# Squares of the attention scores kept in their PSUM banks and masked from there

## The chip, the cores and the metric

The kernel runs on one NeuronCore of one Trainium2 chip. The metric is the device time of one execution in microseconds, the median of several runs. Five engines work beside each other, each with its own queue: TensorE (PE, matrix products into PSUM), VectorE (DVE), ScalarE (ACT), GpSimd (POOL) and SyncE (SP, here only DMA issues). They are ordered by semaphores that the kernel counts by hand.

## The reference, cut to what matters

One layer of a small language model on 8 sequences of 256 tokens with 128 features: byte and n-gram embeddings (six gathers of table rows per token) with an encoding product, then attention, then eight experts with top-1024 selection. The change touches the attention. Its feature map is the Taylor expansion of exp to second order:

```python
def taylor_feature_map(x):
    off = x[..., _IU] * x[..., _JU]
    diag = x * x
    return jnp.concatenate([jnp.ones_like(x[..., :1]), x / _RRD, diag / (_RD * _R2), off / _RD], axis=-1)
...
q = taylor_feature_map(q)
k = taylor_feature_map(k)
kv = k[..., None, :] * v[..., :, None]
kv_cum = jnp.cumsum(kv, axis=2)
num = jnp.einsum('bhtf,bhtdf->bhtd', q, kv_cum)
k_cum = jnp.cumsum(k, axis=2)
den = jnp.einsum('bhtf,bhtf->bht', q, k_cum)[..., None] + EPS
y = num / den
```

The product of two feature vectors is 1 + s/4 + (s/4)^2/2, with s the score q.k. The kernel computes it as ((s/4 + 1)^2 + 1)/2, with causal masking; the factor 1/2 falls out in the division.

## The kernel before

The 16 tiles of 128 tokens are worked as 8 sequences of two tiles. For sequence n, POOL gathers 12 blocks of table rows (6 n-gram lengths, 2 tiles; `gather`, line 388) by indirect DMA into one of two row buffers in `arena`. PE sums them (`sum_rows`, L1061), encodes (`encode`), transposes (`transpose_x`) and projects (`project`). Then for each half of the heads (`odd` = 0, 1), `scores` (L1091) multiplies k by q for four heads into PSUM banks 4 to 7, 3 x 128 columns of each bank. A group g of 0 to 3 is two heads, that is two banks: 4 and 5 for even g, 6 and 7 for odd g. Groups 0 and 1 belong to the first half of the heads, 2 and 3 to the second.

For each group ACT squares (`square`, L462) the two banks into `probs`, a region of `arena` in SBUF, and DVE masks them there (`weigh`, L765): one instruction (L769) adds 1 to 2 x 256 columns and multiplies them by the triangular mask `tri`, a second (L774) adds 1 to the remaining 2 x 128 columns, which need no mask. PE then multiplies `probs` by the values (`attend`, L1110).

All queues are written out by hand, one `body(n)` per engine and sequence. PE's is: scores(n, 0), sum_rows(n+1), transpose_x2(n-2), transpose_o(n-1), encode(n+1), scores(n, 1), router(n-2), transpose_y(n-1), attend(n, 0), output_project(n-1), transpose_x(n+1), project(n+1), attend(n, 1). ACT's has square(n, 0) and (n, 1) first, then copies, square(n, 2), the root for the next sequence's normalisation, two copies, square(n, 3), and more copies. DVE's has weigh(n, 0) and (n, 1), in the last two sequences the low parts of weights (`low_weights`, L753, L755), then `divide(n-1)`, moments, `low_part(n-2)` (L802) and normalisation of n+1, then weigh(n, 2) and (n, 3), and the second normalisation.

The first expert products are woven into the last two sequences. `hidden(0, 0)` stands in PE's body(6) ahead of attend(6, 0) and writes banks 4 and 5; `hidden(0, 1)` (banks 0 to 3) and `hidden(0, 2)` (4 and 5) stand in body(7). ACT runs gelu(0, 0) (L571) right after square(6, 3), with the copy of `xn_t` (L477) for sequence 7 queued behind it. `output(0, 0)` writes banks 6 and 7. After the sequences come 16 units of expert products, where PE has work nearly all the time.

The semaphores in play: `s_mm` (scores in the banks), `sq_ready` (a group squared, counted 4 per sequence), `p_ready` (two counts per masked group), `o_mm` (an `attend` done).

Of the kernel before, what the change touches and what calls it, by code (L numbers as in the profile page):

```python
# [23 lines left out]
ALU = mybir.AluOpType  # L24
ACT = mybir.ActivationFunctionType
# [6 lines left out]
P = 128  # L32
D = 128
BATCH, SEQ = 8, 256
# [34 lines left out]
def lm_layer(nc, windows, x_flat, table, gates, byte_emb_t, enc_byte_t, enc_ngram_t, b_enc,  # L69
             wq_t, wk_t, wv_t, wo_t, w_router, w1, b1_t, w2, b2_t, out):  # L70
    ctx = ExitStack()
    with ctx:
# [111 lines left out]
        def carve(cols):  # L184
            place[0] += cols
            return arena[:, place[0] - cols:place[0]]

        rows = carve(2 * HALVES * NG * D).rearrange("p (b c d) -> p b c d", b=2, c=HALVES * NG)
        probs = carve(HEADS * 3 * P).rearrange("p (g j t) -> p g j t", g=HEADS // 2, j=2)
# [6 lines left out]
        psum = ctx.enter_context(nc.psum_tensor("psum", [P, 8, 512], F32))  # L196
# [36 lines left out]
        def sem_set(*names):  # L233
            return {n: sem(n) for n in names}

        s = sem_set(

            "in_windows", "in_xbc", "in_gates", "in_enc", "in_wqkv", "in_wo", "in_ffn",

            "masks", "pool_chain", "dve_chain", "gate_exp", "diags", "table_mm",  # L240
            "table_ready", "index_ready",

            "search_masks",
            "onehot_ready", "sums_mm", "sums_ready", "h_mm", "front_chain", "stats_ready",
# [206 lines left out]
        def _(act):  # L451
# [8 lines left out]
                nc.scalar.activation(mean_t[:], ps_sums, ACT.Copy).then_inc(s["sums_ready"], 1)  # L460

            def square(n, i):  # L462
                if n:
                    act.wait_ge(s["o_mm"], 2 * (n - 1) + i // 2 + 1)
                act.wait_ge(s["s_mm"], 2 * n + i // 2 + 1)
                nc.scalar.activation(probs[:, i, :, :], psum[:, 4 + 2 * (i % 2):6 + 2 * (i % 2), 0:3 * P],  # L466
                                     ACT.Square, bias=1.0, scale=0.25).then_inc(s["sq_ready"], 1)

            def root(n, k, ready, done):
                act.wait_ge(s[ready], n + 1)  # L470
# [62 lines left out]
            def body(n):  # L533
                square(n, 0)
                square(n, 1)
                if n + 1 < BATCH:
                    copy_sums(n + 1)
                if n >= 2:
                    x2_copies(n - 2)
                square(n, 2)  # L540
                if n + 1 < BATCH:
                    root(n + 1, 0, "stats_ready", "std_ready")
                if n >= 2:
                    log_copy(n - 2)
                if n:
                    yt_copy(n - 1)
                square(n, 3)
                if n + 2 == BATCH:
                    act.wait_ge(s["in_ffn"], 48)
                    gelu(0, 0)  # L550
                if n + 1 < BATCH:
                    xt_copy(n + 1)
                if 0 < n <= LATE:
                    root(n - 1, 1, "stats2_ready", "std2_ready")
                if n + 1 < BATCH:
                    qk_copies(n + 1)
                    if n + 2 == BATCH:
                        high_hidden(0, 0)
                else:
                    gelu(0, 1)  # L560
                    high_hidden(0, 1)
                o_copy(n)
# [82 lines left out]
        def _(dve):  # L645
            V = nc.vector
# [118 lines left out]
            def weigh(n, g):  # L765

                dve.wait_ge(s["sq_ready"], 4 * n + g + 1)
                d = probs[:, g, :, 0:2 * P]
                V.scalar_tensor_tensor(  # L769
                    out=d, in0=d, scalar=1.0,  # L770
                    in1=tri[:].rearrange("p a q -> p (a q)").unsqueeze(1).to_broadcast([P, 2, 2 * P]),
                    op0=ALU.add, op1=ALU.mult).then_inc(s["p_ready"], 1)
                o = probs[:, g, :, 2 * P:3 * P]
                V.tensor_scalar(o, o, 1.0, None, ALU.add).then_inc(s["p_ready"], 1)  # L774

            def divide(n):

# [40 lines left out]
            def body(n):  # L818
                front = Chain("front_chain", 3 * (n + 1))
                tail = tail_chain(n - 1)  # L820
                weigh(n, 0)
                weigh(n, 1)
                if n >= BATCH - 2:
                    low_weights(n - (BATCH - 2))
                if n:
                    divide(n - 1)
                if n + 1 < BATCH:
                    front_moments(n + 1, front)
                if n >= 2:
                    low_part(n - 2)  # L830
                if n + 1 < BATCH:
                    front_normalise(n + 1, front)
                else:
                    low_hidden(0, 0)
                weigh(n, 2)
                weigh(n, 3)
                if n:
                    tail_moments(n - 1, tail)
                    tail_normalise(n - 1, tail)
                if n + 2 < BATCH:  # L840
                    onehots(n + 2)
                if n >= 2:
                    maximum(n - 2)
                if n + 1 < BATCH:
                    values(n + 1)
# [196 lines left out]
        def _(pe):  # L1042
            mm = nc.tensor.matmul

            def half(a):
                return slice(a * P, (a + 1) * P)
# [44 lines left out]
            def scores(n, odd):  # L1091

                pe.wait_ge(s["qk_ready"], 3 * n + 2 + odd)
                if 4 * n + 2 * odd:
                    pe.wait_ge(s["sq_ready"], 4 * n + 2 * odd)
                if n + 1 == BATCH and not odd:
                    pe.wait_ge(s["hid_ready"], 1)
                for second in range(2):
                    for j in range(4):
                        row = slice(32 * j, 32 * j + 32)  # L1100
                        q, k = qk[row, n % 2, 0, :], qk[row, n % 2, 1 + odd, :]
                        bank = psum[:, 4 + j, :]
                        if second:
                            ins = mm(bank[:, P:2 * P], k[:, half(1)], q[:, half(1)], start=True, stop=True)  # L1104
                        else:
                            mm(bank.rearrange("p (x q) -> p x q", q=P)[:, 0:3:2, :], k[:, half(0)], q,
                               start=True, stop=True)
                ins.then_inc(s["s_mm"], 1)
# [58 lines left out]
            def products(o, wh, wl, xh, xl, first, last):  # L1167

                mm(o, wh, xh, start=first, stop=False)  # L1169
                mm(o, wl, xh, start=False, stop=False)  # L1170
                return mm(o, wh, xl, start=False, stop=last)  # L1171

            def hidden(u, f):

                e, c = UNIT_ORDER[u]
                g = u * FT + f
                if c == 0 and f == 0:
                    pe.wait_ge(s["w1_split"], e + 1)
                if g == 0:
                    pe.wait_ge(s["sq_ready"], 4 * (BATCH - 2) + 3)  # L1180
                if g == 1:
                    pe.wait_ge(s["v_ready"], BATCH)
                    pe.wait_ge(s["qk_ready"], 3 * BATCH)
                if g == 2:
                    pe.wait_ge(s["sq_ready"], 4 * (BATCH - 1) + 3)
                if u in (0, PARTS) and f == 0:
                    pe.wait_ge(s["xlo_ready"], (c + 1) * BATCH // PARTS)
                if g >= 2:
                    pe.wait_ge(s["hid_ready"], g - 1)
                for a in range(2):  # L1190
                    t = slice(c * UNIT + a * CHUNK, c * UNIT + (a + 1) * CHUNK)
                    ins = products(ps_hid[g % 2][:, a * CHUNK:(a + 1) * CHUNK],
                                   w1_hi[:, e % 2, half(f)], w1_lo[:, e % 2, half(f)],
                                   x_hi[:, t], x_lo[:, t], True, True)
                ins.then_inc(s["hid_mm"], 1)

            def output(u, f):

                e = UNIT_ORDER[u][0]
                pe.wait_ge(s["low_ready"], u * FT + f + 1)  # L1200
                if u == 0 and f == 0:
                    pe.wait_ge(s["sq_ready"], 4 * BATCH)
                if UNIT_ORDER[u][1] == 0 and f == 0:
                    pe.wait_ge(s["w2_split"], e + 1)
                if u and f == 0:
                    pe.wait_ge(s["o_taken"], u)
                for a in range(2):
                    t = slice(a * CHUNK, (a + 1) * CHUNK)
                    ins = products(ps_out[:, t], w2_hi[:, e % 2, f, :], w2_lo[:, e % 2, f, :],
                                   hid_hi[:, f, t], hid_lo[:, f, t], f == 0, f == FT - 1)  # L1210
                    if u == UNITS - 1 and f == FT - 1:
                        ins.then_inc(s["last_half"], 1)
                if not (u == UNITS - 1 and f == FT - 1):
                    ins.then_inc(s["oe_mm"], 1)
# [189 lines left out]
```

## Time and profile before

| | us |
|---|---|
| median of 3 runs | 348.28 (347.09 to 348.88) |
| the profiled execution | 351.28 |
| its span, first to last instruction | 349.5 |
| PE busy | 293.3 (84%) |
| DVE busy | 240.1 (69%) |
| ACT busy | 214.6 (61%) |
| POOL busy | 123.4 (35%) |
| mean granted TensorE clock, of full speed | 0.96 |

The profiled execution is one of several and lies 3.0 us above the median. Busy shares are averages over two very different stages: up to about 130 us the embedding and the attention, sequence by sequence, after 158 us the experts, and between them the last two sequences mixed with the first expert products. The chain of work that ended last says which engine set the time in each.

### The profile page before, as it was taken

To read this page: it belongs to the slowest core of one execution; us is meant where nothing else is said; L and a number is where in the kernel's file an instruction comes from. 1 tells how busy PE (TensorE), PEld (TensorE's weight loads), DVE (VectorE), ACT (ScalarE), POOL (GpSimd) and SP (SyncE) were. 2 spreads that over 40 slices of the span, in tenths; PEclk is the share of its full clock that TensorE was granted. 3 is DMA by queue.
4 is the path that set the end of the run, shared out by engine and by line. 5 is a ranking of instruction groups with operands and counts; after the bars stand their busy time and mean duration, and the time that the engine had idled before them with its cause. 6 is when DMAs were issued, how large, how long until landed. Compare 5 with 4: busy or idle time off the path is not lost.

```text
span 349.5 us, 5047 instructions
## 1 busy us (share of the span) xinstructions
PE 293.3 (84%) x1781; PEld 229.0 (66%) x1781; DVE 240.1 (69%) x640; ACT 214.6 (61%) x285; POOL 123.4 (35%) x148
## 2 busy tenths in 40 slices
PE   0067667689778759869999999999999999999994
PEld 0066456567566547637688767877887787778872
DVE  5813336376737754575757888987667898898876
ACT  1223243435515333746798879888897887877770
POOL 7777777777777770000000213003021040400000
PEclk9998899989989996969999999999999999999999
DMA  6522211122212130020000020202565150300003
GB/s 135 174 53 53 54 45 49 50 55 53 55 52 54 48 79 26 3 61 2 0 2 0 1 60 2 60 2 62 212 276 164 44 214 2 120 1 0 2 27 93
DMA packets 13690, 21.35 MB, mean 61 GB/s; under 512 B 2849, under 2 KB 10018, under 8 KB 12578
## 3 DMA queue, kind: packets, MB, share of 16 engines
q1 hardware_dynamic: 10594, 14.74, 12.7%
q0 software_dynamic: 3072, 6.30, 7.1%
q8 instruction: 14, 0.23, 0.3%
q14 instruction: 10, 0.08, 0.1%
HBM read 19.92 MB, written 1.11 MB: 60 GB/s over the span
## 4 chain that ended last, share of the span: by engine, by line
PE 45%; POOL 27%; DVE 11%; issue 11%; ACT 3%; DMA 2%; ACTq 0%; DVEq 0%
POOL arena L388 27%; PE psum L1169 14%; PE psum L1171 13%; PE psum L1170 13%; DVE hid_lo L851 3%; DVE hits L892 3%; ACT hid_hi L579 1%; DMA arena<-in_table,index 1%; PE psum L1165 1%; DVE part L941 1%; DVE acc L955 1%; PE psum L1123 1%; DMA win_i<-in_windows 1%; DVE base L888 0%; PE psum L1149 0%
## 5 line engine op out<-in xcount | busy, mean ns | idle before, releaser
L388 POOL DMA_INDIRECT arena<-in_table,index x96 | 94.9, 988 | 29.7 <-issue 28.6
L851 DVE TENSOR_TENSOR hid_lo<-hid,hid_hi 128x1024 fp32r<-128x1024 f32 x64 | 80.4, 1259 | 18.5 <-ACT hid_hi L579 18.0
L571 ACT ACTIVATE hid<-psum,b 128x1024 f32<-128x1024 f32 x64 | 71.3, 1114 | 22.2 <-PE psum L1171 21.8
L579 ACT ACTIVATE hid_hi<-hid 128x1024 fp32r<-128x1024 f32 x64 | 67.9, 1060 | 1.7
L1169 PE MATMUL psum<-hid_hi,w_hi 128*128 128x512 f32 x128 | 52.1, 407 | 2.1 <-DVE hid_lo L851 1.1
L1169 PE MATMUL psum<-x_hi,w_hi 128*128 128x512 f32 x128 | 51.7, 404 | 0.0
L1170 PE MATMUL psum<-x_hi,w_lo 128*128 128x512 f32 x128 | 50.3, 393 | 0.0
L1171 PE MATMUL psum<-x_lo,w_hi 128*128 128x512 f32 x128 | 50.2, 392 | 0.0
L1171 PE MATMUL psum<-hid_lo,w_hi 128*128 128x512 f32 x128 | 50.1, 391 | 0.0
L1061 PE MATMUL psum<-arena 128*128 128x128 f32 x192 | 29.6, 305 | 24.4 <-DMA arena<-in_table,index 24.4
L1170 PE MATMUL psum<-hid_hi,w_lo 128*128 128x512 f32 x128 | 49.9, 390 | 0.0
L413 POOL TENSOR_TENSOR w_lo<-w_in,w_hi 128x512 fp32r<-128x512 f32 x6 | 10.4, 1733 | 110.6 <-ACT w_hi L518 110.6
L1061 PEld LDWEIGHTS psum<-arena 128*128 128x128 f32 x192 | 25.3, 207 | 28.0 <-DMA arena<-in_table,index 18.5
L466 ACT ACTIVATE arena<-psum 128x768 f32<-128x768 f32 x32 | 24.9, 807 | 21.6 <-PE psum L1104 18.9
L1169 PEld LDWEIGHTS psum<-hid_hi,w_hi 128*128 128x128 f32 x128 | 24.0, 187 | 11.5 <-issue 4.3
L769 DVE SCALAR_TENSOR_TENSOR arena<-arena,tri 128x512 f32<-128x512 f32 x32 | 21.9, 685 | 10.7 <-ACT arena L466 10.7
L1169 PEld LDWEIGHTS psum<-x_hi,w_hi 128*128 128x128 f32 x128 | 24.4, 190 | 5.4 <-issue 0.6
L1171 PEld LDWEIGHTS psum<-x_lo,w_hi 128*128 128x128 f32 x128 | 24.3, 190 | 5.3
L1171 PEld LDWEIGHTS psum<-hid_lo,w_hi 128*128 128x128 f32 x128 | 24.0, 188 | 5.3
L1170 PEld LDWEIGHTS psum<-x_hi,w_lo 128*128 128x128 f32 x128 | 24.4, 190 | 4.7
L1170 PEld LDWEIGHTS psum<-hid_hi,w_lo 128*128 128x128 f32 x128 | 24.1, 188 | 4.3
L460 ACT ACTIVATE mean_t<-psum 128x256 f32<-128x256 f32 x8 | 3.1, 384 | 36.6 <-PE psum L1061 36.6
(167 smaller groups left out, 407.0 us busy)
## 6 DMA issues: line engine op xcount, KB each, us to landing
w_bc<-weights_scratch SPq DMA_DIRECT2D x8, 1024.0 KB, 5.8
w_in<-in_w SPq DMA_DIRECT2D x16, 256.0 KB, 3.1
arena<-in_table,index POOLq DMA_INDIRECT x96, 2.6
out<-w_bc SPq DMA_DIRECT2D x4, 256.0 KB, 2.3
w_bc<-in_x_flat SPq DMA_DIRECT2D x1, 512.0 KB, 5.7
win_i<-in_windows SPq DMA_DIRECT2D x1, 64.0 KB, 2.0
encb<-in_enc_byte_t SPq DMA_DIRECT2D x1, 64.0 KB
encn<-in_enc_ngram_t SPq DMA_DIRECT2D x1, 64.0 KB
```

The source lines that it names most:

```text
L388: nc.gpsimd.indirect_dma_start(rows[:, n % 2, a * NG + k, :], None, table, bass.IndirectOffsetOnAxis(ap=index[:, n * HALVES + a, k:k + 1], ...
L413: nc.gpsimd.tensor_tensor(w1_lo[:, par, :], w1_in[:, par, :], w1_hi[:, par, :].bitcast(F32), ALU.subtract)\
L466: nc.scalar.activation(probs[:, i, :, :], psum[:, 4 + 2 * (i % 2):6 + 2 * (i % 2), 0:3 * P], ACT.Square, bias=1.0, scale=0.25).then_inc(s[ ...
L571: nc.scalar.activation(hid[:, g % HID_SLOTS, :], ps_hid[g % 2], ACT.Gelu, bias=b1[:, UNIT_ORDER[u][0], f:f + 1]).then_inc(s["hid_ready"], 1)
L579: nc.scalar.activation(hid_hi[:, f, :], hid[:, g % HID_SLOTS, :], ACT.Copy)\
L769: V.scalar_tensor_tensor(out=d, in0=d, scalar=1.0, in1=tri[:].rearrange("p a q -> p (a q)").unsqueeze(1).to_broadcast([P, 2, 2 * P]), op0= ...
L851: V.tensor_tensor(hid_lo[:, f, :], hid[:, g % HID_SLOTS, :], hid_hi[:, f, :].bitcast(F32), ALU.subtract).then_inc(s["low_ready"], 1)
L892: last = V.tensor_scalar(hits[:, j, :], key[:], cand[:, j + 1:j + 2].bitcast(F32), None, ALU.is_ge, ALU.add, accum_out=cnt[:, j:j + 1])
L1061: ins = mm(ps_sums[:, half(a)], rows[:, n % 2, a * NG + k, :], gate_diag[:, a, k, :], start=k == 0, stop=k == NG - 1)
L1169: mm(o, wh, xh, start=first, stop=False)
L1170: mm(o, wl, xh, start=False, stop=False)
L1171: return mm(o, wh, xl, start=False, stop=last)
```

## The change

The squares no longer go to `probs`. ACT writes them back over the scores, in the same two PSUM banks. DVE's masking reads the banks and writes `probs`: the masked and the unmasked part each by one instruction as before, with another source. ACT's wait for `attend` of the previous sequence (it guarded `probs`) moves to DVE, which is now the engine that overwrites it. PE must not write the banks until DVE has read them, so five waits of PE go from `sq_ready` (square done) to `p_ready` (masking done): in `scores`, in the first and third `hidden`, and in the first `output`.

```diff
             def square(n, i):
-                if n:
-                    act.wait_ge(s["o_mm"], 2 * (n - 1) + i // 2 + 1)
                 act.wait_ge(s["s_mm"], 2 * n + i // 2 + 1)
-                nc.scalar.activation(probs[:, i, :, :], psum[:, 4 + 2 * (i % 2):6 + 2 * (i % 2), 0:3 * P],
-                                     ACT.Square, bias=1.0, scale=0.25).then_inc(s["sq_ready"], 1)
+                sq = psum[:, 4 + 2 * (i % 2):6 + 2 * (i % 2), 0:3 * P]
+                nc.scalar.activation(sq, sq, ACT.Square, bias=1.0, scale=0.25).then_inc(s["sq_ready"], 1)
...
             def weigh(n, g):
 
                 dve.wait_ge(s["sq_ready"], 4 * n + g + 1)
-                d = probs[:, g, :, 0:2 * P]
+                if n:
+                    dve.wait_ge(s["o_mm"], 2 * (n - 1) + g // 2 + 1)
+                sq = psum[:, 4 + 2 * (g % 2):6 + 2 * (g % 2), 0:3 * P]
                 V.scalar_tensor_tensor(
-                    out=d, in0=d, scalar=1.0,
+                    out=probs[:, g, :, 0:2 * P], in0=sq[:, :, 0:2 * P], scalar=1.0,
                     in1=tri[:].rearrange("p a q -> p (a q)").unsqueeze(1).to_broadcast([P, 2, 2 * P]),
                     op0=ALU.add, op1=ALU.mult).then_inc(s["p_ready"], 1)
-                o = probs[:, g, :, 2 * P:3 * P]
-                V.tensor_scalar(o, o, 1.0, None, ALU.add).then_inc(s["p_ready"], 1)
+                V.tensor_scalar(probs[:, g, :, 2 * P:3 * P], sq[:, :, 2 * P:3 * P], 1.0, None, ALU.add)\
+                    .then_inc(s["p_ready"], 1)
...
                 if 4 * n + 2 * odd:
-                    pe.wait_ge(s["sq_ready"], 4 * n + 2 * odd)
+                    pe.wait_ge(s["p_ready"], 2 * (4 * n + 2 * odd))
...
                 if g == 0:
-                    pe.wait_ge(s["sq_ready"], 4 * (BATCH - 2) + 3)
+                    pe.wait_ge(s["p_ready"], 2 * (4 * (BATCH - 2) + 3))
...
                 if g == 2:
-                    pe.wait_ge(s["sq_ready"], 4 * (BATCH - 1) + 3)
+                    pe.wait_ge(s["p_ready"], 2 * (4 * (BATCH - 1) + 3))
...
                 if u == 0 and f == 0:
-                    pe.wait_ge(s["sq_ready"], 4 * BATCH)
+                    pe.wait_ge(s["p_ready"], 2 * 4 * BATCH)
```

## Rows read from the trace of the kernel before

**Rows 1.** The page: the chain that ended last, by engine, by line.
```profile
PE 45%; POOL 27%; DVE 11%; issue 11%; ACT 3%; DMA 2%; ACTq 0%; DVEq 0%
POOL arena L388 27%; PE psum L1169 14%; PE psum L1171 13%; PE psum L1170 13%; DVE hid_lo L851 3%; DVE hits L892 3%; ACT hid_hi L579 1%; DMA arena<-in_table,index 1%; PE psum L1165 1%; DVE part L941 1%; DVE acc L955 1%; PE psum L1123 1%; DMA win_i<-in_windows 1%; DVE base L888 0%; PE psum L1149 0%
```

**Rows 2.** The chain in order of time (start, duration, what), and timeline at 127.38.
```profile
4.86 1.21 POOL arena L388
...
127.38 3.53 DMA arena<-in_table,index
...
127.38 1.30 POOL L388 DMA_INDIRECT arena<-in_table,index  x1 [0.30 <-issue]
```

**Rows 3.** Line 388 alone: its durations, then length, busy (count), clock, DMA.
```profile
L388 POOL DMA_INDIRECT arena<-in_table,index x96: 940/944/1668, 4.9 to 127.4; - x96
...
4.80:128.70 123.90, 94.88 (x96) 0.94 0.25 65
```

**Rows 4.** Timeline around 44 us: start, duration, engine, line, operation, shapes.
```profile
43.88 0.68 DVE L769 SCALAR_TENSOR_TENSOR arena<-arena,tri 128x512 f32<-128x512 f32 x1
43.92 1.67 POOL L388 DMA_INDIRECT arena<-in_table,index  x1 [0.31 <-issue]
44.48 0.28 DVE L774 TENSOR_SCALAR arena<-arena 128x256 f32<-128x256 f32 x1
```

**Rows 5.** Timeline around 109.5 us, POOL and DVE.
```profile
109.21 0.95 POOL L388 DMA_INDIRECT arena<-in_table,index  x1 [0.31 <-issue]
...
109.64 0.62 DVE L731 TENSOR_SCALAR xn<-h,mv,rstd 128x128 f32<-128x128 f32 x2
```

**Rows 6.** DVE's groups by shape: count, busy us, mean ns, idle before.
```profile
L741 DVE COPY h<-psum 128x256 f32<-128x256 f32 x8 | 3.3, 418 | 0.0
...
L941 DVE SCALAR_TENSOR_TENSOR part<-psum,b,w_bc 128x512 f32<-128x512 f32 x2 | 1.5, 748 | 0.2 <-PE psum L1171 0.2
```

**Rows 7.** Timeline of 136 to 142 us, behind the last gather.
```profile
136.88 0.81 ACT L466 ACTIVATE arena<-psum 128x768 f32<-128x768 f32 x1 [3.59 <-PE psum L1104]
...
137.79 0.47 PE L1169 MATMUL psum<-x_hi,w_hi 128*128 128x512 f32 x1
...
138.73 0.68 DVE L769 SCALAR_TENSOR_TENSOR arena<-arena,tri 128x512 f32<-128x512 f32 x1
...
139.33 0.28 DVE L774 TENSOR_SCALAR arena<-arena 128x256 f32<-128x256 f32 x1
...
139.49 1.28 ACT L571 ACT_TABLE_LOAD   x1 [0.50 <-PE psum L1171]
...
140.79 1.11 ACT L571 ACTIVATE hid<-psum,b 128x1024 f32<-128x1024 f32 x1
...
141.80 0.38 ACT L477 ACTIVATE xn_t<-psum 128x256 f32<-128x256 f32 x1
```

**Rows 8.** The chain in order of time, from the squares of sequence 7 on.
```profile
145.81 0.84 ACT arena L466
...
147.57 0.60 DVE arena L769
148.18 0.20 DVE arena L774
...
150.41 0.34 DVE x_lo L802
...
150.88 1.01 PE psum L1165 x2
```

**Rows 9.** Timeline at 147.6 us: scores(7, 1).
```profile
147.63 0.71 PE L1106 MATMUL psum<-qk 32*128 32x256 f32 x8
```

**Rows 10.** Stretches: length, busy of PE, PEld, DVE, ACT, POOL (count), clock, DMA, GB/s.
```profile
137.10:147.30 10.20, 9.03 (x82) 6.39 (x81) 5.78 (x19) 8.47 (x15) 0.73 (x1) 1.00 0.01 2
147.30:150.70 3.40, 1.26 (x20) 0.88 (x18) 3.33 (x11) 1.47 (x4) 0.00 (x0) 1.00 0.08 12
150.70:157.60 6.90, 6.15 (x29) 3.76 (x30) 4.20 (x12) 3.52 (x5) 0.31 (x1) 0.51 0.24 71
```

## The prediction

> **What bounds the kernel now.** I read three views, in this order. First the page's summary of the chain that ended last: POOL holds 27% of the span, all of it line 388, the indirect gathers, and PE 45% [rows 1]. Then the chain in order of time: from 4.86 us to 128.68 us it is nothing but gathers, each after about 0.3 us of issue, and then, from the last one's start, 3.53 us until it has landed [rows 2, 4]. So for the first 129 us every sequence's attention work only fills time between gathers. Whatever changes there on PE, ACT or DVE is free, unless it changes the gathers themselves. Behind 130.9 us the chain runs through PE, ACT and DVE with hardly a pause, and from about 158 us on it is mostly PE. A microsecond moved in the last gather's landing moves the end.
>
> **Part 1: the gathers.** They take 94.88 us, 96 of them, with a median of 0.944 [rows 3]. 82 take 0.94 to 0.95 us; with 0.944 for all, the sum would be 90.62, so 4.26 us are stretch. The first gather (1.21) runs beside the hash arithmetic and the last (1.30, [rows 2]) beside the two weight subtractions of lines 753 and 755; 0.26 and 0.35 us of stretch are theirs and stay. The other 12 (the first takes 1.05 at 33.84, the last 1.06 at 126.02) hold 3.65 us, and each of these 12 overlaps the masking step of lines 769 and 774. One of them shows the pattern: the gather issued at 43.92 takes 1.67 us, with L769 starting at 43.88 and L774 at 44.48 [rows 4]. Both of these DVE instructions now read and write the buffer in SBUF; L769 reads the mask `tri` from SBUF too. Other DVE work of the same kind as L774 does not do this: at 109.64 two L731 instructions, SBUF to SBUF, lie across a gather that takes 0.95 [rows 5]. So I hold L769 with two inputs from SBUF responsible, most likely, with L774 as the helper. The change takes one of L769's two SBUF inputs and L774's only one away and reads them from PSUM. I take the whole 3.65 us as gain; the bounds are 0 (the stretch comes from something that stays, such as the writes or `tri`) and 3.65.
>
> The Trainium skill's page "SBUF — State Buffer", section "Who interferes with whom", says that a DVE instruction with two SBUF inputs contends with a GpSimd instruction that reads SBUF, that a two-port perf mode takes the shared port pair for the whole instruction, and that one with at most one SBUF input outside those modes does not contend. By that page the whole stretch goes, as I take it. The page infers that descriptor generation is held through the write interface, by which L774 and not L769 would be the culprit; both lose the property, so the sum is the same.
>
> **Part 2: the cost of one masking pair.** L774 takes 0.28 us undisturbed. The nearest row for 128x256 from PSUM is the copy of line 741, 0.418: +0.13. For L769 the nearest is L941 on 512 elements from PSUM, 0.748 against 0.68: +0.07 [rows 4, 6]. So +0.20 us per pair, bounds 0 to +0.3. Of the 32 pairs 26 lie in the stretch where the gathers set the pace, and these hide them. Without that cover they would cost 5.2 us. What counts are the few behind it.
>
> The page "VectorE: DVE Perf Modes", section "Why PSUM operands drop a tier", speaks against the change: an fp32 operand in PSUM holds an instruction at one element per cycle, where SBUF allows two. Its cycle table (58 cycles fixed from SBUF, 120 from PSUM) gives, as an estimate of that page, +0.26 us for the pair. The sum would be 0.2 us worse.
>
> The squares (L466) now write to PSUM. No row shows ACT writing there; they take 0.81 us for 768 elements [rows 7] and I take no change, bounds -0.1 and +0.1 each, three of them on the path below: -0.3 to +0.3.
>
> **Part 3: the waits that only change place.** ACT no longer waits for `o_mm` before a square; DVE does before the masking. PE issues both `attend`s of a sequence ahead of the next one's `scores`, so whoever has waited for the scores has waited for `o_mm` already. Worth nothing on either engine.
>
> **Part 4: the banks are held longer.** PE waited for the square, now it waits for the masking behind it. In `scores(n, 0)` the masked groups were already needed by `attend` ahead of it; in `scores(n, 1)` up to n = 6 the gathers' landing lies between. Two places are behind the last gather.
>
> *hidden(0, 0)*, the first expert product, uses banks 4 and 5. Before, it waited for square(6, 2), which ends at 137.69, and starts at 137.79. Now it waits for the masking of that group, which on DVE is queued behind the normalisation of sequence 7 (it needs the root that ACT does after that square): L769 at 138.73, L774 from 139.33 to 139.61. With +0.20 that is 139.81, and 0.10 to the start: 139.91, a delay of 2.12 us [rows 7]. Queued behind it on PE are attend(6, 0), output_project(5), transpose_x(7) and project(7). On ACT the gelu waits for it, with its table load (139.49, 1.28) and 1.11 us, and the copy of xn_t (141.80), on which project(7) and scores(7) wait, is queued behind that gelu. There is no gap between them: table load, gelu, copy follow within 0.1 us [rows 7]. So the 2.12 us reach the copy in full and the chain after it. This is the largest loss.
>
> *scores(7, 1)* started at 147.63 [rows 9], after the transposes ahead of it. Now it waits for the masking of group 1 of sequence 7 (148.18 plus 0.28 in the old timing, plus 0.4), 1.2 us later relative to the chain. It is covered: the chain goes from that masking through DVE's weight subtractions, division and x_lo to the router at 150.88 [rows 8], 2.4 us, in which PE has nothing else; the scores take 1.0 us of it and the square after them 0.8, and DVE asks for that square only behind x_lo. Without this cover it would cost 1.2. What isn't covered: the two masking pairs of sequence 7 themselves stand on the chain on DVE, +0.40 us [rows 8].
>
> output(0, 0) stands behind attend(7, 1), which needs every masking anyway, and hidden(0, 2) behind the router, two transposes, attend(7, 0) and an output projection, while the masking it asks for is DVE's next work behind x_lo: nothing.
>
> **The sum.** -3.65 + 2.12 + 0.40 = -1.13 us. Against the profiled execution (351.28, of which the span is 349.5 and 1.78 lie around it) that is 350.15. The median of the other runs is 3.0 us lower, 348.28; I put the same difference there: 347.15, or 347.2.
>
> **Rivals.**
> 1. *The gathers don't get shorter* (slower). The stretch belongs to `tri` or to the writes, or DVE's longer instructions meet as many gathers. Then only the losses are left: 348.28 + 2.52 = 350.8. For it: the mask read and the writes stay in SBUF, and some overlaps stretch a gather by only 0.03 to 0.1. Against: L731's SBUF writes do nothing [rows 5]. It is slower by over 0.5% once less than 0.8 (2.52 - 1.74) of the 3.65 us comes back. Chance 0.15.
> 2. *The clock.* The new wait leaves PE idle for about 2.1 us before 139.9. The granted clock had fallen after two such places: PE busy 1.26 of 3.4 us from 147.3, then 0.51 of full speed (the 1.2 GHz level) for the next 6.9 us [rows 10]. If it falls here too, the rest of hidden(0, 0) runs at 1.2 instead of 2.4 GHz, +0.7 us, and what follows it is half covered by the gelu; up to +1.5 in all, +1.1 in the middle: 348.3. Against: there was more PE work around this place, 9.03 of 10.2 us at full clock [rows 10]. Chance 0.2.
> 3. *The delay of hidden(0, 0) is given back* by work that waits later for something else (for instance weights or PE's own backlog from 158 us on): 348.28 - 3.65 + 0.4 = 345.0. Against: the chain shows no wait of 2 us behind it except those that shift with it. Chance 0.1.
> 4. Forecast, 347.2, with its own range 346.2 to 348.3 by the bounds of the pairs and squares: 0.55.
>
> **How the numbers follow.** The range takes the forecast, rival 2 and most of rival 3, and stretches toward rival 1, for the scatter of the runs too (347.09 to 348.88): 345.0 to 350.0. A measurement of this kernel can tell about 0.5%, 1.74 us, from no change. Faster than 346.5: rival 3 and a third of the forecast, 0.30. Slower than 350.0: rival 1 and the tail of rival 2, 0.17. Within: 0.53.
>
> **What the new profile would show.** Gathers: 96 in about 91.3 us, the last one ending near 125.0, none beside the masking over 0.96. L774 near 0.42, L769 near 0.75. hidden(0, 0) starting about 2.1 us after PE's transposes before it, released by DVE's L774. The copy of xn_t some 1.5 us earlier than now in absolute time (3.65 less 2.12), the router of sequence 5 some 1.1 earlier, and that difference to the end. I am wrong if gathers still take over 93 us, if PE doesn't wait at hidden(0, 0), or if the granted clock between 140 and 145 us is below 1.

## The result, and the profile after

Median of 20 runs each: 346.15 us with the change (343.41 to 347.80), 348.51 before (345.85 to 352.48). The ratio is 0.9934, 95% interval 0.9908 to 0.996, that is 2.3 us faster (1.4 to 3.2). The forecast was 1.1 us faster, 347.2, in a range of 345.0 to 350.0. In all ratios here, runs more than 1.5% above the fastest of their kernel are left out (5 of 12 of e2, 4 of 12 of e9, the profiled one among them, 1 of 12 of e7), while each median is over all runs.

A second measurement of the same two kernels (e11, below) gave the ratio 0.9872 (0.9815 to 0.9929), 4.5 us faster. Both intervals say faster, and they overlap from 2.5 to 3.2 us; by the medians it is 2.4 and 3.2.

The profiled execution took 343.68 us, with a span of 341.9, 7.6 us less than the profiled one before. More than half of that difference is the clock's (5.3 us, worked out below).

The page of the changed kernel, engines and granted clock in 40 slices, the chain by engine and the groups of gathers and squares:

```profile
span 341.9 us, 5047 instructions
...
PE 286.6 (84%) x1781; PEld 224.6 (66%) x1781; DVE 243.6 (71%) x640; ACT 213.9 (63%) x285; POOL 119.8 (35%) x148
...
PEclk9998999898999999999999999999999999999998
...
PE 44%; POOL 27%; DVE 12%; issue 12%; ACT 3%; DMA 1%; DVEq 0%; ACTq 0%
...
L388 POOL DMA_INDIRECT arena<-in_table,index x96 | 90.9, 946 | 29.8 <-issue 28.7
...
L465 ACT ACTIVATE psum<-psum 128x768 f32<-128x768 f32 x32 | 24.7, 795 | 19.1 <-PE psum L1104 19.1
```

The chain looks as before [rows 1]. But the 96 gathers now take 90.9 us, where they took 94.9 [rows 3]. POOL got faster, though no POOL instruction was changed.

Line 388 alone, from the first gather to the last (length, busy, clock, DMA):

```profile
4.80:124.80 120.00, 90.86 (x96) 0.96 0.26 67
```

The chain in order of time at the last gather (start, duration, what), against [rows 2]:

```profile
122.50 0.95 POOL arena L388
123.44 0.30 issue
123.75 2.60 DMA arena<-in_table,index
126.34 0.04 issue
126.39 0.71 PE psum L1061 x4
```

The last gather ends at 124.69 (before: 128.68), and PE starts on its rows at 126.39 (before: 130.95). So 4.0 us come from the gathers and another 0.6 from the landing: 1.70 us from the last gather's end to PE's start, before 2.27.

DVE's masking pair by shape (busy, mean ns, idle before), against [rows 4, 6]:

```profile
L769 DVE SCALAR_TENSOR_TENSOR arena<-psum,tri 128x512 f32<-128x512 f32 x32 | 21.9, 684 | 9.1 <-ACT psum L465 9.1
...
L773 DVE TENSOR_SCALAR arena<-psum 128x256 f32<-128x256 f32 x32 | 13.3, 416 | 0.0
```

The second instruction costs 0.13 us more than its undisturbed 0.28; the first costs nothing more. ACT's squares are 12 ns shorter (795 against 807).

The timeline behind the last gather, against [rows 7]:

```profile
129.66 0.80 ACT L465 ACTIVATE psum<-psum 128x768 f32<-128x768 f32 x1 [1.59 <-PE psum L1104]
...
131.51 0.68 DVE L769 SCALAR_TENSOR_TENSOR arena<-psum,tri 128x512 f32<-128x512 f32 x1
132.11 0.41 DVE L773 TENSOR_SCALAR arena<-psum 128x256 f32<-128x256 f32 x1
...
132.63 0.47 PE L1169 MATMUL psum<-x_hi,w_hi 128*128 128x512 f32 x1 [2.13 <-issue]
...
134.34 1.28 ACT L569 ACT_TABLE_LOAD   x1 [2.56 <-PE psum L1171]
...
135.63 1.11 ACT L569 ACTIVATE hid<-psum,b 128x1024 f32<-128x1024 f32 x1
...
136.64 0.38 ACT L475 ACTIVATE xn_t<-psum 128x256 f32<-128x256 f32 x1
```

The square ends at 130.46. hidden(0, 0) starts 2.17 us after it, when L773 is done (132.52); before, it started 0.10 after it. The 2.13 us of idle PE are the bank held for the masking; the page calls them "issue" because it finds no releaser. Table load, gelu and the copy of xn_t then follow without a gap, as before, all late by this.

The same chain for sequence 7, against [rows 8], and scores(7, 1) in the timeline, against [rows 9]:

```profile
140.65 0.84 ACT psum L465
...
142.54 0.60 DVE arena L769
143.13 0.33 DVE arena L773
...
145.42 0.42 DVE x_lo L802
...
145.98 0.59 PE psum L1165 x2
...
143.61 0.71 PE L1106 MATMUL psum<-qk 32*128 32x256 f32 x8 [1.07 <-DVE arena L773]
```

From square(7, 0) to scores(7, 1) it is 2.96 us, before 1.82, and to the router 5.33, before 5.07. Scores are 1.14 later and the router only 0.26: this wait is hidden behind DVE's work, the two longer L773 are not.

### The profile page after: what moved, and what is told of

The parts are those of the page before. It is cut to its first block, busy times and chain, and to the rows that moved or that the text cites. A ratio compares the mean times of both kernels' runs of the same rounds, so it can differ in the third digit from the quotient of the medians.

```text
span 341.9 us, 5047 instructions
## 1 busy us (share of the span) xinstructions
PE 286.6 (84%) x1781; PEld 224.6 (66%) x1781; DVE 243.6 (71%) x640; ACT 213.9 (63%) x285; POOL 119.8 (35%) x148
## 4 chain that ended last, share of the span: by engine, by line
PE 44%; POOL 27%; DVE 12%; issue 12%; ACT 3%; DMA 1%; DVEq 0%; ACTq 0%
POOL arena L388 26%; PE psum L1169 14%; PE psum L1171 13%; PE psum L1170 13%; DVE hid_lo L851 4%; DVE hits L892 3%; ACT hid_hi L577 2%; DVE part L941 1%; DMA arena<-in_table,index 1%; DVE acc L955 1%; PE psum L1165 1%; DMA win_i<-in_windows 1%; DVE base L888 1%; PE psum L1123 0%; PE psum L1314 0%
## 5 line engine op out<-in xcount | busy, mean ns | idle before, releaser
L388 POOL DMA_INDIRECT arena<-in_table,index x96 | 90.9, 946 | 29.8 <-issue 28.7
L465 ACT ACTIVATE psum<-psum 128x768 f32<-128x768 f32 x32 | 24.7, 795 | 19.1 <-PE psum L1104 19.1
L769 DVE SCALAR_TENSOR_TENSOR arena<-psum,tri 128x512 f32<-128x512 f32 x32 | 21.9, 684 | 9.1 <-ACT psum L465 9.1
```

What stands on the lines that cost most here:

```text
L388: nc.gpsimd.indirect_dma_start(rows[:, n % 2, a * NG + k, :], None, table, bass.IndirectOffsetOnAxis(ap=index[:, n * HALVES + a, k:k + 1], ...
L465: nc.scalar.activation(sq, sq, ACT.Square, bias=1.0, scale=0.25).then_inc(s["sq_ready"], 1)
L769: V.scalar_tensor_tensor(out=probs[:, g, :, 0:2 * P], in0=sq[:, :, 0:2 * P], scalar=1.0, in1=tri[:].rearrange("p a q -> p (a q)").unsqueez ...
```

## The experiments

Most of what follows is read off landmarks within one trace, since single times scatter by several microseconds. Each column but the ratio is from the profiled execution. "Landing" is from the last gather's end to PE's start on its rows; "wait" from the end of square(6, 2) to hidden(0, 0); "to gelu" from hidden(0, 0) to its gelu; "rest" from PE's start on the last rows to the last instruction; "half clock" is the time between the last gather's end and 330 us in which the granted clock was 0.5.

| kernel | gathers, sum | landing | wait | to gelu | rest | half clock | ratio to before |
|---|---|---|---|---|---|---|---|
| before | 94.9 | 2.27 | 0.10 | 3.00 | 218.6 | 13.7 | |
| changed | 90.9 | 1.70 | 2.17 | 3.00 | 215.5 | 0 | 0.9934 |
| e1_early | 91.1 | 1.60 | 0.10 | 3.01 | 213.3 | 0 | 0.9832 |
| e2_late | 95.4 | 1.60 | 2.17 | 3.35 | 219.1 | 10.2 | 1.0052 |
| e3_ts_sbuf | 90.9 | 1.60 | 2.22 | 3.00 | 219.4 | 10.2 | |
| e4_stt_sbuf | 93.3 | 1.60 | 2.36 | 3.00 | 215.7 | 0 | |
| e5_weigh_first | 90.8 | 1.66 | 1.17 | 3.00 | 217.3 | 6.8 | 0.9887 |
| e6_hidden_later | 90.9 | 1.60 | 2.25 | 3.01 | 215.5 | 3.4 | 0.9890 |
| e7_before_delay | 95.5 | 1.60 | 0.11 | 3.00 | 214.8 | 3.4 | 0.9947 |
| e8_early_hidden_later | 91.0 | 1.61 | 2.23 | 3.00 | 216.6 | 6.8 | 0.9879 |
| e9_waits_only | 96.1 | 2.27 | 2.03 | 3.98 | 221.5 | 17.1 | 1.0062 |
| e10_early_again | 90.9 | 1.60 | 0.10 | 2.99 | 216.3 | 6.8 | 0.9811 |
| e11_after_again | 91.3 | 1.62 | 2.17 | 4.28 | 216.8 | 3.4 | 0.9872 |

Most of the scatter of "rest" is the clock. Kernels with the same form behind the last gather can be compared: in the old form (e1, e7, e10, before) the rest is 213.3, 214.8, 216.3 and 218.6 with 0, 3.4, 6.8 and 13.7 us at half clock; in the changed form (changed, e11, e3) 215.5, 216.8 and 219.4 with 0, 3.4 and 10.2. That is 0.35 to 0.45 us lost per microsecond at half clock.

e3 and e4 leave part of the computation out and were run once each, so only their traces are read.

### The change cut in two: before and behind the last gather

`from_banks(n, g)` chooses the form of each group, and each wait of PE goes with the form of the last group it covers. This is e1; e2 has `>=` in place of `<`.

```diff
+        def from_banks(n, g):
+            return 4 * n + g < 4 * (BATCH - 2) + 2
...
-                nc.scalar.activation(sq, sq, ACT.Square, bias=1.0, scale=0.25).then_inc(s["sq_ready"], 1)
+                nc.scalar.activation(sq if from_banks(n, i) else probs[:, i, :, :], sq, ACT.Square, bias=1.0,
+                                     scale=0.25).then_inc(s["sq_ready"], 1)
...
+                sq = psum[:, 4 + 2 * (g % 2):6 + 2 * (g % 2), 0:3 * P] if from_banks(n, g) else probs[:, g, :, :]
...
+            def free_banks(groups):
+                if from_banks(*divmod(groups - 1, 4)):
+                    pe.wait_ge(s["p_ready"], 2 * groups)
+                else:
+                    pe.wait_ge(s["sq_ready"], groups)
```

> The changed form (squares in their banks, masked from there) for every group up to sequence 6, group 1, and the old form (squares into probs, PE waits for the square) for the last six groups. It keeps what the change does beside the gathers and takes away what it does behind them. Theory (the gathers give back 4.0 us and the landing some 0.5, the held banks and the slower masking take 2.1 + 0.3): gathers sum to about 91 us, hidden(0, 0) starts within 0.2 us of the square of group 2, and the kernel is about 2.3 us faster than the changed one, 4.5 faster than the kernel before (ratio 0.987). Rival (the bank wait is given back later, and the measured 2.3 us are all the gathers bring): no faster than the changed kernel, ratio 0.993.

> The mirror image: the old form up to sequence 6, group 1, the changed form for the last six groups. Theory: the gathers are as before (94 to 95 us), hidden(0, 0) starts 2.1 us later after the square of group 2, and the kernel is 2.1 to 2.4 us slower than the kernel before (ratio 1.006 to 1.007). Rival (the wait is given back later): ratio within 0.002 of 1. Rival (the wait costs the clock too): over 3 us slower, with a granted clock of 0.5 in a stretch between hidden(0, 0) and scores(7, 0).

e1: 342.14 us, ratio 0.9832 (0.9787 to 0.9876), better than the changed kernel. e2: ratio 1.0052 (1.0002 to 1.0101), slower than before, if barely beyond its interval; its 12 runs spread from 349.1 to 355.6 with a median of 352.9, against 348.8 before. The halves have opposite signs, as the theory said. The wait follows the form: 0.10 in e1, 2.17 in e2. From e1 to the changed kernel the rest grows from 213.3 to 215.5, in two profiles where the clock stayed at full speed behind the landing: the held bank and the slower masking cost 2.2 us.

In e2 the granted clock fell right behind the new wait (length, busy of PE, PEld, DVE, ACT, POOL, clock, DMA, GB/s):

```profile
129.20:138.00 8.80, 6.38 (x54) 5.10 (x54) 8.26 (x23) 3.59 (x9) 3.20 (x8) 1.00 0.24 67
138.00:142.00 4.00, 3.87 (x25) 2.08 (x24) 0.34 (x1) 2.49 (x3) 0.00 (x0) 0.57 0.01 4
```

and its gelu came 3.35 us after hidden(0, 0) started, where all profiles with the clock at full speed there show 2.99 to 3.01. That is the prediction's rival on the clock, at 0.35 us up to this point.

### Which operand stretches the gathers

```diff
+            V.memset(idle_src[:], 1.0).then_inc(link.sem, 1)
...
-                V.tensor_scalar(probs[:, g, :, 2 * P:3 * P], sq[:, :, 2 * P:3 * P], 1.0, None, ALU.add)\
+                V.tensor_scalar(probs[:, g, :, 2 * P:3 * P], idle_src[:, :, 0:P], 1.0, None, ALU.add)\
```

That is e3: the second masking instruction reads a constant from SBUF. In e4 it is the first one:

```diff
-                    out=probs[:, g, :, 0:2 * P], in0=sq[:, :, 0:2 * P], scalar=1.0,
+                    out=probs[:, g, :, 0:2 * P], in0=idle_src[:], scalar=1.0,
```

> The changed kernel, but the second masking instruction (tensor_scalar, 128x256) reads a constant buffer in SBUF in place of the banks, so that it is SBUF to SBUF as before; the unmasked third of the attention weights is a constant, so part of the computation is left out. The first masking instruction still reads PSUM and the mask. If the two-input instruction (L769) stretched the gathers, as I took to be most likely: the gathers stay at about 91 us and the tensor_scalar takes 0.28. If the tensor_scalar did: gathers back at 93 to 95 us, single ones of 1.3 us and more.

> The changed kernel, but the first masking instruction (scalar_tensor_tensor, 128x512) reads a constant buffer in SBUF in place of the banks, so that it has two SBUF inputs as before; the masked part of the weights doesn't depend on the scores, so part of the computation is left out. The second still reads PSUM. If two SBUF inputs stretch the gathers: 93 to 95 us in sum. If it needs the tensor_scalar from SBUF: about 91 us. If it needs both together: 91 us here and in the run with the tensor_scalar alone.

Line 389 of each (min, median, max ns of the 96 gathers), and a meeting of the two instructions in each; first e3:

```profile
L389 POOL DMA_INDIRECT arena<-in_table,index x96: 940/944/1206, 4.8 to 123.8; - x96
...
42.36 0.67 DVE L772 SCALAR_TENSOR_TENSOR arena<-psum,tri 128x512 f32<-128x512 f32 x1
42.62 0.94 POOL L389 DMA_INDIRECT arena<-in_table,index  x1 [0.30 <-issue]
42.95 0.28 DVE L776 TENSOR_SCALAR arena<-idle_src 128x256 f32<-128x256 f32 x1
```

then e4:

```profile
L389 POOL DMA_INDIRECT arena<-in_table,index x96: 940/944/1452, 4.8 to 126.2; - x96
...
73.55 0.68 DVE L772 SCALAR_TENSOR_TENSOR arena<-idle_src,tri 128x512 f32<-128x512 f32 x1
73.65 1.40 POOL L389 DMA_INDIRECT arena<-in_table,index  x1 [0.30 <-issue]
74.15 0.42 DVE L776 TENSOR_SCALAR arena<-psum 128x256 f32<-128x256 f32 x1
```

With one SBUF input in the big instruction, the gather takes 0.94 though the tensor_scalar lies SBUF to SBUF in the middle of it; in the whole run only the first gather, beside the hash, is over 1.1. With two SBUF inputs the gather takes 1.40 though the tensor_scalar reads PSUM. Sums: 90.9 and 93.3 us. So the two-input instruction stretches gathers by itself, 2.4 us here, and the tensor_scalar by itself doesn't; beside a gather it is the one that gives way at times (up to 0.50 us for 0.28 in e3). Where both read SBUF, the sum is 4.0 us higher (before), 4.5 in e2. Part of this is the tensor_scalar in the company of the first. Where the two-input instruction started 0.21 to 0.24 us ahead of the gather, the gather took 1.47 to 1.49 us with both reading SBUF (five meetings, in before, e7 and e9), and 1.27 and 1.28 in e4. Of the 27 meetings of the old form in which it started up to 0.3 us ahead (before, e2, e7, e9), 16 took about 0.2 us longer than e4's at the same lead, and 11 did not; none of e4's five did. Why only some, no run shows. The Trainium skill's page "SBUF — State Buffer", section "Who interferes with whom", has the two-input rule, which these numbers bear out. The same section infers that descriptor generation is held up through the write side, so by the two-port modes and not by an instruction with two inputs; e3 and e4 speak against that.

### What the wait at hidden(0, 0) consists of

e5 moves one masking pair on DVE ahead of the normalisation:

```diff
+                if n + 2 == BATCH:
+                    weigh(n, 2)
                 if n + 1 < BATCH:
                     front_normalise(n + 1, front)
...
-                weigh(n, 2)
+                if n + 2 != BATCH:
+                    weigh(n, 2)
```

> The changed kernel with one masking pair moved on DVE: in sequence 6 the masking of group 2 goes ahead of the normalisation of sequence 7, which waits for the root that ACT does behind the same square. hidden(0, 0) waits for this masking. Theory (the 2.1 us before hidden(0, 0) are the square's way through root, reciprocal, normalisation and masking on DVE, and reach the end in full): hidden(0, 0) starts 1.2 us after the square of group 2 in place of 2.2, and the kernel gains 1.0 us (ratio to before 0.990). Rival (the loss is the masking's own duration): no change from the changed kernel, 0.993. The normalisation is 1.0 us later, hidden behind gelu and its table load.

Measured: 345.18 us, ratio 0.9887 (0.9829 to 0.9945), wait 1.17. The timeline of e5:

```profile
130.39 0.69 DVE L769 SCALAR_TENSOR_TENSOR arena<-psum,tri 128x512 f32<-128x512 f32 x1
...
131.00 0.41 DVE L773 TENSOR_SCALAR arena<-psum 128x256 f32<-128x256 f32 x1
...
131.52 0.47 PE L1172 MATMUL psum<-x_hi,w_hi 128*128 128x512 f32 x1 [1.12 <-issue]
```

The masking follows the square at once and the wait is the pair's own time. So 1.0 of the 2.1 us was the queue position behind the normalisation. From PE's start on the last rows to square(7, 0) it is 13.25 us, against 14.26 in the changed kernel: the 1.0 us arrives in full up to there. The whole rest is longer (217.3 against 215.5), with 6.8 us at half clock behind it.

e6 gives PE other work first:

```diff
                     transpose_x(n + 1)
+                    if n + 2 == BATCH:
+                        hidden(0, 0)
                     project(n + 1)
...
                 square(n, 3)
+                if n + 1 < BATCH:
+                    xt_copy(n + 1)
                 if n + 2 == BATCH:
                     act.wait_ge(s["in_ffn"], 48)
                     gelu(0, 0)
-                if n + 1 < BATCH:
-                    xt_copy(n + 1)
```

(`hidden(0, 0)` is taken from its old place ahead of `attend(n, 0)`.)

> The changed kernel with hidden(0, 0) behind attend(6, 0), output_project(5) and transpose_x(7) on PE, and on ACT the copy of xn_t ahead of the gelu. PE has 1.6 us of work for the 2.1 us in which it waits. Theory: nothing stands idle for the masking, gelu's table load and gelu cover the projection; scores(7, 0) start 1.2 to 1.6 us earlier, and the granted clock has less reason to fall: ratio to before 0.989. Rival (gelu is late by the same amount and holds the qk copies just as long): 0.993.

Measured: 344.75 us, ratio 0.9890 (0.984 to 0.9941). hidden(0, 0) starts as late as in the changed kernel, but square(7, 0) comes 12.73 us after PE's start on the last rows, 1.53 earlier: the copy and the projection have left the path. As expected, the ratios of e5 and e6 lie below the changed kernel's first one. But their intervals overlap it, and its second one, 0.9872, lies below both. What each order is worth is shown by the landmarks alone, not by the ratios.

> The run with the changed form only up to sequence 6, group 1, plus the order of hidden(0, 0) from the run before the last (hidden behind transpose_x, gelu behind the copy of xn_t). Here hidden(0, 0) has nothing to wait for. Theory: 1.6 us of PE work ahead of it delay gelu by as much as the copy and projection behind it save: within 0.5 us of the run without the reordering (342.1). Rival (the reordering is worth something by itself): 1 us faster than that.

e8 is e1 with this order: 344.75 us, ratio 0.9879 (0.9831 to 0.9926). Square(7, 0) comes at 12.79 us, in e1 at 12.28. Where nothing has to be waited for, the order costs 0.5 us up to there, the bound of the expectation. By the medians it is 2.6 us, a miss (1.2 against e10); in e8's profile the clock was at half for 6.8 us behind this place, in e1's never.

### The late landing

```diff
+                if e == 2:
+                    sp.wait_ge(s["sums_mm"], BATCH)
                 load_weights(e, e % 2)
```

> The kernel before, with SP's load of the third expert's weights (512 KB) held until PE has summed the last gathered rows. In the kernel before this load is issued at 128.5, just as the last gather's descriptors are done (128.68), and the last rows land 2.3 us after it, against 1.7 us in the changed kernel, where the load is issued 1.0 us after the last gather. If the load delays the landing: the landing takes 1.6 to 1.7 us after the last gather's end here too, and the kernel gains about 0.6 us (ratio 0.998). If not: the landing stays at 2.3 us and the ratio at 1.

The timeline of e7, last gather, rows, load:

```profile
127.98 1.29 POOL L390 DMA_INDIRECT arena<-in_table,index  x1 [0.30 <-issue]
...
130.87 0.71 PE L1063 MATMUL psum<-arena 128*128 128x128 f32 x4 [1.83 <-DMA arena<-in_table,index]
...
131.68 0.33 SPq L316 DMA_DIRECT2D w_in<-in_w  x1
```

The landing is 1.60 us instead of 2.27, with the gather as stretched as before (1.29). In e9, where the load is issued 0.18 us ahead of the last gather's end as in the kernel before, it is 2.27 again; in the other profiles, with the load 1.0 us and more behind that end, 1.60 to 1.70. So the load of 512 KB delays the last rows by 0.67 us, and the change avoided most of that by accident. The subtractions that release the load moved by 1.1 us against the last gather's end: 0.35 because that gather is no longer stretched, 0.26 for two longer masking pairs ahead of them, and 0.55 because the squares of sequence 6 start 2.1 us ahead of the last gather and not 2.65. Where these squares fall among the gathers differs from kernel to kernel (0.05 ahead in e2, 0.54 in e5), and no run was made on that.

The ratio was 0.9947 (0.9907 to 0.9988), 1.8 us faster (0.4 to 3.2), and the landing alone accounts for 0.67. The clock may give the rest. First the kernel before, then e7, with the columns as above:

```profile
130.20:137.10 6.90, 6.15 (x36) 5.24 (x36) 2.42 (x10) 1.26 (x4) 0.53 (x2) 0.51 0.22 75
...
129.30:138.00 8.70, 6.99 (x64) 5.12 (x65) 4.92 (x17) 4.22 (x9) 1.81 (x7) 1.00 0.23 70
```

In the two profiles with the late landing (before, e9) the clock fell while PE still waited for the last rows, and from its start on them to the end of square(6, 2) it took 6.74 us. It takes 4.07 to 4.15 at full clock, so the fall cost 2.6 us there. Of the 11 profiles with the earlier landing two (e3, e10) had a fall at this place, of half the length (5.6 and 5.7 us). That the late landing brings the fall about is suggested by this and not shown.

### The waits alone, and repetitions

e9 is the kernel before with PE's waits on `p_ready`, as in the diff of the change, and nothing else of it. These are four statements in the kernel, where the text ahead and the expectation count five.

> The kernel before with PE's five waits moved from the square to the masking and nothing else: squares still go to probs, which is masked there. Theory (the held banks alone cost 1.9 us, at hidden(0, 0), and nothing elsewhere; the masking on the path is no longer): gathers 94 to 96 us as before, hidden(0, 0) starts 2.0 us after the square of group 2, scores(7, 1) start about 0.9 us later relative to the square ahead of them but the router of sequence 5 only by the 1.9 us; ratio 1.005 to 1.006 if the clock plays no part. With the clock falling behind the new wait in some of the runs: up to 1.01.

> The changed form up to sequence 6, group 1, and the old form behind it, once more, beside the changed kernel on one chip. By the terms (gathers 4.0, landing 0.6, no bank wait): ratio 0.987. The first measurement gave 0.983 (0.979 to 0.988). If the bank wait and the slower masking behind the last gather cost 2.2 us, this is 0.6% below the changed kernel of the same batch; if they cost what the two first ratios say (1.0%), the new wait costs clock as well.

> The changed kernel itself, on the same chip as the two runs before. Ratio 0.9934 as in the result, bounds 0.991 to 0.996. From the start of the last four row sums to the end of the span it needs 215.5 us where the granted clock doesn't fall behind them; the profile of this run says how much more it is when it does.

e9: ratio 1.0062 (1.0016 to 1.0108), wait 2.03. The held banks alone make it slower. e10: ratio 0.9811 (0.9756 to 0.9866), lower than the 0.987 of the terms. e11, the changed kernel again: 0.9872 (0.9815 to 0.9929), below the 0.991 to 0.996 that its expectation gave. The kernel before had a median of 348.5 then and 348.9 here, the changed one 346.2 and 345.8. The quotient of e10 and e11 is 0.994, 2.1 us, what the two "rest" values gave (2.2). In e11 the granted clock fell behind the wait (columns as above):

```profile
129.40:132.80 3.40, 1.45 (x20) 0.64 (x12) 3.04 (x13) 2.11 (x5) 0.00 (x0) 1.00 0.01 2
132.90:136.30 3.40, 3.32 (x14) 2.09 (x18) 0.91 (x2) 0.34 (x1) 0.00 (x0) 0.50 0.00 0
```

hidden(0, 0) ran at 1.2 GHz and its gelu came 4.28 us after its start, 1.28 late.

## Why the prediction was right, and where its sizes were off

The mechanism came true, gain and loss each in its place. The number, -1.1 us, is about half of the smaller measured one (-2.3), and the range of 345.0 to 350.0 held no change as well (348.5), so that the time fell into it says little. What follows are the terms.

**The gathers** (forecast -3.65, bounds 0 and -3.65). Measured -4.0, beyond the bound: I had left the last gather's 0.35 us where it was, beside the weight subtractions. In the changed kernel these start later relative to the last gather (L751 at 124.34 beside 123.75) and it takes 0.94. The culprit named as most likely, L769 with two SBUF inputs, was right: e4 has it alone, and e3 clears L774 by itself. Calling L774 the helper was right for part of the meetings, at about 0.2 us each.

**The landing.** No term of the sum had it, and that the load moved was luck. It gave 0.57 us, shown by e7 and e9. The row was there: 3.53 us from the last gather's start to its rows [rows 2], 1.30 of it the gather, against a usual total of 2.6.

**The masking pair** (forecast +0.20). Measured +0.13. The tensor_scalar was as read off the copy of line 741; the first instruction, for which L941 stood in, costs 684 ns against 685. The source in PSUM costs this instruction nothing (in e4, with both inputs in SBUF, it takes 685 too), so what makes L941 longer is something else about it, such as its scalar from a buffer; that wasn't tried. By the Trainium skill's page "VectorE: DVE Perf Modes", section "Why PSUM operands drop a tier", the tensor_scalar had to lose its double rate, and it did (285 to 416 ns). The estimate with the fixed cycles of that page's table (+0.26 for the pair) was twice what came.

**hidden(0, 0)** (forecast 2.12 us late). Measured 2.07 (2.17 less 0.10), in full to the end of the stage (e1 against the changed kernel, e5). The steps named, root and normalisation on DVE ahead of the masking, are e5's 1.0 us.

**scores(7, 1)** (forecast 1.2 later, hidden) measured 1.14 later, hidden up to the router. **The two pairs of sequence 7** (forecast +0.40) measured +0.26.

The sum with the measured terms: -4.0 - 0.57 + 2.07 + 0.26 = -2.2 us. The ratio of 20 runs each gives -2.3, but that they agree is partly luck: the second measurement gives -4.5 (-2.5 to -6.5), and the sum has no term for the clock, which the runs do show. By the mean granted clock that each run lists, the kernel before was at half clock for 27.5 us of an execution (mean of its 51 runs in the batches of e1, e5 and e9), the changed kernel for 17.9 (26 runs). Only what lies behind the last gather costs, at about 0.4 us per microsecond, and how much of the 9.6 us lies there the means don't tell. So the clock gave the change something between nothing and an estimated 4 us.

**The signs named ahead.** The sum of the gathers, the last one's end (124.69), the wait and the granted clock of 1.00 came as written. L769 did not (0.68, forecast 0.75). The copy of xn_t came 5.2 us earlier than in the profile before and the router 4.9, where 1.5 and 1.1 were forecast: the landing and the half clock behind it in the profile before, 3.2 us together, were in neither.

**Rivals.** "The gathers don't get shorter" fell (90.9 us; what stayed, the writes and `tri`, is in e3 too), though its price was fair: e2, which keeps the stretch and the losses, is 1.8 us slower, e9 2.2; I had said 2.5. "The delay is given back" fell with e1. "The clock" is half true: of the six profiles in which PE stood idle for the new wait of 2.0 us and more, three (changed, e3, e4) show no fall there, and e2, e9 and e11 do, at +0.35, +0.98 and +1.28 us up to the gelu. I had put 1.1 and a chance of 0.2.

**The clock between the profiles.** The profiled kernel before had the clock at half speed in 130.2 to 137.1 and 150.7 to 157.6 [rows 10], the changed one nowhere between its last gather and its last 3 us. The old form of that stage takes 213.3 us with the clock up (e1) and took 218.6 then: 5.3 us. With the 2.2 us of loss this makes the changed kernel's rest 3.0 us shorter, and with 4.56 for the earlier rows 7.6. Whoever compares only the two profiles reads three times the gain.

What stays open: e1 and e10 are 5.9 and 6.6 us faster than before, and the terms say 4.6. The least gain that their intervals allow is 4.3 and 4.7. Fewer falls of the clock would do that: their runs were at half clock for 18.3 us in the mean, against 27.5. But how many of these lay behind the last gather is known only for the profiled executions.

## What to carry to other kernels

An engine that isn't on the path can hold back one that is: look whether the pacing engine's own instructions are all the same length, and if not, what lies beside the long ones. The price of holding a buffer for one step more depends on where the releasing instruction stands in its queue, and not only on how long it takes: here half of it was a normalisation in front. And a change may be split by stage: this one was worth making up to the last gather and not behind it (342 to 344 us against 346). And before the spans of two profiles are compared, the time at half clock in the stage that sets the time belongs beside them.

## What the runs showed of the hardware

A DVE instruction with two SBUF inputs beside an indirect gather's issue stretched it from 0.94 to as much as 1.45 us by itself (e4), and to 1.87 with the SBUF-to-SBUF tensor_scalar in its company (e2). With one of its inputs in PSUM no gather beside it was over 0.95 us, in any profile. A direct load of 512 KB, issued 0.18 us before the last gather's end, delayed its rows by 0.67 us (before and e9 against e7). In-place squaring in PSUM took 795 ns against 807 into SBUF. A DVE instruction of 128x512 took 684 ns with one input in PSUM and 685 with both in SBUF; a tensor_scalar of 128x256 took 416 from PSUM and 285 from SBUF. The last 215 us of one and the same kernel took 213.3 us in one profile and 216.3 in another (e1, e10), with 0 and 6.8 us at half clock.
